# Node tables stored from 128 partitions into tensors of 3200 rows, with the first buffers' free signals given earlier

## The edit

The three table tensors get 128 x 25 = 3200 rows instead of 3125, and every part is stored from 128 partitions instead of 125. The rows 3125 to 3199 are read by no index. Partitions 96 to 127 of the tile `tab` are zeroed once by ScalarE (ACT) at the start of the kernel. The fourteen increments with which DVE frees the first buffers of all stages stand ahead of the block that prepares the counting tables, not behind it. The store of the output goes through the same `node_view`; it keeps 3125 rows and 125 partitions.

```diff
-        T128 = dram("table128", (N_NODES, 128))
-        T128A = dram("table128a", (N_NODES, 128))
-        T64 = dram("table64", (N_NODES, D))
+        T128 = dram("table128", (128 * NT, 128))
+        T128A = dram("table128a", (128 * NT, 128))
+        T64 = dram("table64", (128 * NT, D))
...
         def node_view(table, part):
 
-            return table.rearrange("(p t) w -> p t w", p=NP)[:, part]
+            return table.rearrange("(p t) w -> p t w", t=NT)[:, part]
...
-                    sp.dma_start(node_view(TABLE[p], part), tab[0:NP, part, 0:w]).then_inc(tab_w[kd], 16)
+                    sp.dma_start(node_view(TABLE[p], part), tab[:, part, 0:w]).then_inc(tab_w[kd], 16)
                     if p == 6:
-                        sp.dma_start(node_view(T128A, part), rows_of(0)[:, part]).then_inc(tab_w[kd], 16)
+                        sp.dma_start(node_view(T128A, part), all_rows_of(0)[:, part]).then_inc(tab_w[kd], 16)
...
             act.dma_start(src_rows, src_seq.rearrange("b p k -> b (p k)")).then_inc(src_in, 16)
+            nc.scalar.memzero(tab[96:128])
             act.wait_ge(inited, 1)
...
-                    act.dma_start(node_view(T128, slice(t0, t0 + m)), tab[0:NP, t0:t0 + m]).then_inc(tab_w[0], 16)
+                    act.dma_start(node_view(T128, slice(t0, t0 + m)), tab[:, t0:t0 + m]).then_inc(tab_w[0], 16)
...
+            v.engine_nop().then_inc(scanned[0], FREE)
+            v.engine_nop().then_inc(scanned[1], FREE)
...
+            v.engine_nop().then_inc(windowed, FREE)
+            v.engine_nop().then_inc(summed, FREE)
+            v.engine_nop().then_inc(pick_red, FREE)
+
             pairs = [a.rearrange("p (i k) -> p i k", k=GROUPED) for a in (dstf, scr, brow[0:1, :])]
...
             v.engine_nop().then_inc(cnt_prep, 1)
 
-            v.engine_nop().then_inc(scanned[0], FREE)
-            v.engine_nop().then_inc(scanned[1], FREE)
...
-            v.engine_nop().then_inc(windowed, FREE)
-            v.engine_nop().then_inc(summed, FREE)
-            v.engine_nop().then_inc(pick_red, FREE)
             v.engine_nop().then_inc(inited, 1)
```

More of the change, by code:

```diff
@@ L1618, in _ @@
                 TT(tab[0:NP, part, 64:128], h[0:NP, part], bc(dinv2[0:NP, part, 1], D), ALU.mult).then_inc(tab_ready[0], 1)
+            v.engine_nop().then_inc(scanned[0], FREE)
+            v.engine_nop().then_inc(scanned[1], FREE)
+            v.engine_nop().then_inc(back[0], FREE)
+            v.engine_nop().then_inc(back[1], FREE)
+            v.engine_nop().then_inc(evac[0], FREE)
+            v.engine_nop().then_inc(evac[1], FREE)
+            v.engine_nop().then_inc(transposed[0], FREE)
+            v.engine_nop().then_inc(transposed[1], FREE)
+            v.engine_nop().then_inc(m_ready, FREE)
+            v.engine_nop().then_inc(counted, FREE)
+            v.engine_nop().then_inc(pick_evac, FREE)
+            v.engine_nop().then_inc(windowed, FREE)
+            v.engine_nop().then_inc(summed, FREE)
+            v.engine_nop().then_inc(pick_red, FREE)
             pairs = [a.rearrange("p (i k) -> p i k", k=GROUPED) for a in (dstf, scr, brow[0:1, :])]
```

## The computation

```python
edge_index = jnp.stack([src, dst])
h = jnp.maximum(_layernorm(x, axis=-1), 0.0)
x = x + _L0_gnn_ref(h, edge_index, edge_weight, ...)   # h[src] * norm, summed by dst; two signs of weight
h = jnp.maximum(_layernorm(x, axis=-1), 0.0)
x = x + _L1_gnn_ref(h, edge_index)                     # three rounds of normalised sums
h = jnp.maximum(_layernorm(x, axis=-1), 0.0)
x = x + _L2_gnn_ref(h, L2_gnn_W, L2_gnn_b, src, dst)   # segment_max of h[src]
h = jnp.maximum(_layernorm(x, axis=-1), 0.0)
x = x + _L3_gnn_ref(src, dst, h, edge_attr_3, ...)     # segment softmax of w1[dst] - w2[src] + d(attr)
```

## Where the time went without the edit

| | |
|---|---|
| median of 3 runs | 4188.54 us (4184.06 to 4188.87) |
| the profiled execution's own time | 4207.26 us |
| its span | 4205.4 us |
| mean granted TensorE clock | 0.821 |
| busy: PE, DVE, POOL, ACT | 3271.4, 3060.4, 2851.1, 1909.6 us |
| gathers from the tables (line 778) | 2842 instructions, about 944 ns each |

### Profiler output for the unedited kernel

The page is one execution under the profiler, slowest core; times in us unless marked ns, Lnnn a source line. Parts: engine busy times, 40 slices in busy tenths (PEclk is TensorE's granted clock), DMA queues, the critical chain, the costliest instruction groups (busy, mean ns, idle before and its releaser), DMA issues. The chain is left out here.

```text
span 4205.4 us, 80756 instructions
## 1 busy us (share of the span) xinstructions
PE 3271.4 (78%) x23696; PEld 2411.6 (57%) x23696; DVE 3060.4 (73%) x7739; ACT 1909.6 (45%) x2411; POOL 2851.1 (68%) x2976
## 2 busy tenths in 40 slices
PE   0777877776888888888696999999857777777773
PEld 0555555554555555554496878788745555555552
DVE  8666666665777777777745878777628888888886
ACT  2577777775666666666550111111123333333331
POOL 5777777774777777777202777777657777777774
PEclk9888888997656665656698999999958888889886
DMA  3333333332222222222101333333326666666663
GB/s 90 91 98 97 100 99 100 101 101 64 66 66 67 65 66 65 65 65 68 29 2 32 87 81 88 84 86 87 79 73 177 186 190 184 184 189 186 184 186 117
DMA packets 399312, 425.08 MB, mean 101 GB/s; under 512 B 227782, under 2 KB 292515, under 8 KB 399130
## 3 DMA queue, kind: packets, MB, share of 16 engines
q0 software_dynamic: 95392, 173.06, 17.3%
q1 hardware_dynamic: 234898, 121.14, 10.4%
q10 hardware_dynamic: 68968, 130.18, 8.6%
HBM read 259.36 MB, written 164.74 MB: 101 GB/s over the span
## 5 line engine op out<-in xcount | busy, mean ns | idle before, releaser
L778 POOL DMA_INDIRECT Rg<-table,idx x2058 | 1977.3, 961 | 975.4 <-issue 939.3
L935 PE MATMUL PS<-Rg 128*64 128x40 f32 x6272 | 508.5, 272 | 113.9 <-issue 52.3
L935 PEld LDWEIGHTS PS<-Rg 128*64 128x64 f32 x6272 | 483.3, 184 | 172.1 <-issue 172.1
L778 POOL DMA_INDIRECT Z<-table128a,idx x392 | 370.0, 944 | 149.1 <-issue 140.6
L869 PE MATMUL PS<-rows,Z 125*128 125x192 bf16 x4900 | 429.5, 249 | 37.4 <-DVE Z L2061 37.4
L778 POOL DMA_INDIRECT Z<-table,idx x392 | 369.8, 943 | 119.5 <-issue 108.2
L869 PEld LDWEIGHTS PS<-rows,Z 125*128 125x128 bf16 x4900 | 406.5, 99 | 58.8 <-issue 57.9
L2061 DVE TENSOR_SCALAR Z<-Z,nidc 125x512 bf16<-125x512 f16 x1225 | 375.3, 376 | 2.1 <-DMA Z<-src_of_pe_chunks 2.1
L893 PE MATMUL PS<-Rg,hot_p 128*125 128x300 bf16 x784 | 250.5, 445 | 155.7 <-DVE Rg L1715 153.2
L1731 DVE TENSOR_TENSOR_SCAN Rg<-keep,Rg,PS 64x1024 f32<-64x1024 uint8 x98 | 229.2, 2339 | 165.1 <-PE PS L855 157.4
L945 PEld LDWEIGHTS PS<-Z 125*128 125x128 bf16 x2450 | 232.6, 105 | 179.5 <-issue 174.7
(11 more groups left out here) (332 smaller groups left out, 6339.8 us busy)
## 6 DMA issues: line engine op xcount, KB each, us to landing
states<-Z ACTq DMA_DIRECT2D x98, 768.0 KB
Rg<-table,idx POOLq DMA_INDIRECT x2058
w_at_starts<-acc SPq DMA_DIRECT2D x49, 512.0 KB
encoded_attr<-Rg ACTq DMA_DIRECT2D x98, 256.0 KB
states<-Rg ACTq DMA_DIRECT2D x98, 256.0 KB
Z<-w_at_starts SPq DMA_DIRECT2D x196, 128.0 KB
Z<-encoded_attr SPq DMA_DIRECT2D x98, 256.0 KB
keep<-keep_flags SPq DMA_DIRECT2D x98, 128.0 KB
```

The source lines that it names most:

```text
L778: nc.gpsimd.indirect_dma_start(ring[:, s, to, 0:w], None, table, bass.IndirectOffsetOnAxis(idx[:, s, k:k + 1], 0)).then_inc(gathered[kd][s ...
L935: last = nc.tensor.matmul(PS[half, s, 0:WB], rows_k, hotd[:, s, q, k, :], start=(k == 0), stop=(k == 7), skip_group_check=True)
```

## Measured

The kernel needs nearly the same time, 0.34% less.

| | before | after |
|---|---|---|
| median | 4188.54 us (7 runs, 4184.06 to 4191.05) | 4173.12 us (7 runs, 4168.14 to 4177.73) |
| ratio | | 0.9966, 95% interval 0.9955 to 0.9977 |
| span of the profiled execution | 4205.4 us | 4175.9 us |

The kernel is 15.4 us faster by the medians (0.34%); the interval reaches from 9.6 to 18.8 us. The two profiled executions differ by more, 29.5 us, so what the change does has to be read stretch by stretch.

What follows compares the result with a forecast made beforehand. The change was taken to act only where a table is stored and a pass begins, through faster stores. The terms 3 + 2 + 8 - 1 = 12 us lead from 4188.5 to about 4177 us, range 4167 to 4186 us.

Steps and rivals of the forecast that it cites:

- A store from 125 partitions runs on some five of sixteen engines, one from 128 on all: Table stores: 125 partitions use some five of sixteen engines at about 100 GB/s; 128 use all, about three times the rate.
- Pass 6 gives 8 us: Between POOL's last scatter and first gather of pass 6: nearly all of its 8.89 us idle time goes, 8 us.
- Pass 0 gives nothing: Pass 0: gathers could start near 97 instead of 107.88, but the first matmul using them follows a busy PE: 0.
- Pass 1 gives 3 us: Pass 1, where PE waits 3.42 us for the gathers: the last, smallest store lands about 3 us earlier, 3 us.
- Pass 5 gives 2 us: Pass 5: DVE's 2.10 us wait for a load queued behind the stores goes, 2 us; the gathers have slack.
- The zeroing costs 1 us: Kernel start: zeroing 32 partitions on ACT takes about 2.8 us, partly in idle time, so 1 us is lost.

Runs made afterwards that it cites:

- 127-partition store: The changed kernel storing from 126 partitions in pass 0, 127 in pass 1, 128 in pass 5, 120 and 5 in pass 6: 4215.86 us (one run).

## Review

### Why the prediction was right, and where a term was off

The forecast was 4177 us, 12 us below the kernel before, as the sum of 0 for pass 0, 3 for pass 1, 2 for pass 5, 8 for pass 6 and 1 us given back at the start. The measured median is 4173.12 us, 15.4 us less (9.6 to 18.8).

**The main cause is the number of DMA engines that a table store uses, and most of the gain that can be located lies ahead of pass 6, where the stretch from the last scatter to the first product fell from 21.1 to 12.6 us.** With every store put back to 125 partitions, and the rest of the change kept, the kernel took 4187.54 us, 0.9999 of the kernel before. With the stores of pass 6 alone from 128 partitions it took 4174.68 us, 0.9968 (0.9953 to 0.9982). The table has the lengths of stretches in the profiled executions, each the difference of two starts in the timeline (us), one execution per kernel. "Pass 6 only" and "not pass 6" say which stores are from 128 partitions, "late signals" is the change with the free signals in their old place, and "cut at 112" is the kernel before with each store in two, of 112 and 13 partitions. The last four kernels are those whose stores ahead of pass 1 are spread.

```
                                       before   all    pass 6   not     after    late    cut
                                                at 125  only    pass 6          signals  at 112
start to last write of pass 1's table  1029.7  1022.1  1021.8  1021.3  1024.1   1019.7  1025.0
last write to first product, pass 1      20.1    20.2    20.2    17.7    17.7     17.5    18.9
last write to end of layer 1           1222.6  1223.0  1221.9  1219.5  1223.2   1222.2  1223.0
end of layer 1 to first cast, pass 5     41.2    40.7    41.2    40.3    40.2     40.2    40.0
that cast to last scatter (body, 5)     829.5   816.2   817.7   813.9   815.6    815.0   821.4
last scatter to first product, pass 6    21.1    21.4    12.7    21.3    12.6     12.6    12.6
that product to first node row (body)  1016.1  1015.1  1015.5  1015.9  1015.2   1015.8  1015.8
```

The end of layer 1 is the start of its residual add, the first cast of pass 5 turns PE's first products into the next operand on ACT, and the first node row is POOL's first gather behind pass 6.

1. *A store from 125 partitions runs on some five of sixteen engines, one from 128 on all.* Right, though it had been read only from a busy share of 0.2 to 0.3, and the rate rose about fourfold where three times had been expected. Stores from 127 partitions moved 25 to 27 GB/s, from 125 about 100, from 126 about 300 and from 128 about 400 GB/s, in the order of 1, 5, 14 and 16, the largest divisors up to 16. The same bytes cut into 112 and 13 partitions took 4174.73 us (0.9962 of the kernel before), with no padding at all. The Trainium skill states this rule in "DMA: Bandwidth & Descriptors", section "Why a DMA increments its semaphore by 16 and not by 1": a DMA is given the largest number of engines up to 16 that divides the slowest dimension, and 127 partitions go to one engine. The trace agrees: 127 partitions ran at 25 to 27 GB/s, the lowest of the four rates.

2. *Pass 6 gives 8 us, because POOL waits 8.89 us for the tables after its last scatter.* Right. The wait is gone and the first product comes 8.5 us sooner, in every kernel whose pass 6 stores are spread; its body is the same to 1 us, so nothing is given back.

3. *Pass 0 gives nothing, though the gathers start 11 us sooner.* Right: moving the signals and starting the gathers early bought nothing that can be measured. The gathers began at 96.51 instead of 107.88 us; then POOL stood still until a buffer came free. Rows from the timeline of the kernel after:

```profile
122.27 3.82 PE L945 MATMUL PS<-Z 125*128 125x198 bf16 x25
...
128.63 0.94 POOL L778 DMA_INDIRECT Rg<-table,idx  x1 [14.54 <-PE PS L935]
```

   It went on at 128.63 us, against 128.52 before, with 14.54 us of idle time where 3.23 us had been. The two full buffers waited for PE, which multiplies DVE's masks (line 945) up to its first product with gathered rows at 126.02 us. With the free signals put back in their old place the kernel took 4172.5 us, no slower than with them moved.

4. *Pass 1 gives 3 us.* The wait went as forecast, but its worth at the end isn't shown. POOL's first gather came 3.0 us sooner after the table's last write (3.6 us behind it instead of 6.6) and PE's first product 2.4 us sooner. The stretch from that write to the end of layer 1 is 1221.9 to 1223.0 us in the three kernels that store pass 1 from 125 partitions and 1219.5 to 1223.2 us in the four others: the executions differ among themselves by more than the gain. A large delay is passed on: with the 127-partition store the gathers of pass 1 came 50.5 us later than after the change and the stretch grew by 43.6 us.

5. *Pass 5 gives 2 us.* About half of it. The 2.10 us for which DVE waited for its load are gone, but the first fifty matmuls behind it took 7.05 instead of 5.97 us, and the cast behind them gained 1.0 us. PE had been idle for 35.4 us ahead of them (37.4 before) and ran them at a granted clock of 0.50 (1.2 GHz) for the first 5.7 us or so, before the change for the first 3.5 us, and then at the full 2.4 GHz. Over all kernels of the table the cast comes 40.7 to 41.2 us after the end of layer 1 with stores from 125 partitions and 40.0 to 40.3 us with the others, 0.4 to 1.2 us sooner.

6. *The zeroing costs 1 us.* It costs nothing that a trace shows. It took 2.87 us on ACT and held the index search back by 0.20 us, 6.80 to 7.00 us, but by POOL's first scalar gather, 46.89 us before and 46.81 us after, that had been made up. The last of these gathers did begin 0.9 us later, at 82.82 instead of 81.88 us; in the kernel with the stores cut at 112, which zeroes nothing, it began at 82.94 us.

What can be located sums to 8.5 for pass 6, 0.4 to 1.2 for pass 5 and at most the 2.4 us of pass 1: 9 to 12 us. The medians say 15.4, with the near end of the interval at 9.6 us; against the 26 further runs of the kernel before (4187.2 us) they say 14.1. The 3 to 6 us between the located sum and 15.4 are not attributed. With all stores but those of pass 6 from 128 partitions the kernel took 4181.24 us, 0.9985 (0.9974 to 0.9996), so passes 0, 1 and 5 are worth something, 2 us or more together; no stretch shows more than is said above. The forecast's 12 us fit the located part in part by luck: 1 us too much in pass 5 and 1 us charged for a zeroing that cost nothing cancel, and the term of pass 1 is unproven.

The difference between the spans of the two first traces, 29.5 us, is mostly not the change. 5.6 us of it lie ahead of the last write of pass 1's table, a stretch that varies from 1019.7 to 1025.0 us among the other kernels of the table whatever their stores. Another 13.9 us lie in the body of pass 5, 829.5 against 815.6 us, but with all stores back at 125 partitions that body took 816.2 us. Two windows of the kernel before (us, busy time of each engine, granted clock, DMA share, GB/s), and the same two, counted from the pass's start, of the kernel with 125 partitions put back:

```profile
2400.00:2500.00 100.00, 90.75 (x862) 76.73 (x860) 74.20 (x163) 12.78 (x24) 75.68 (x74) 0.95 0.32 79
...
2700.00:2800.00 100.00, 94.55 (x887) 79.80 (x885) 74.45 (x166) 12.78 (x24) 77.14 (x76) 0.95 0.34 83
```

```profile
2393.00:2493.00 100.00, 93.90 (x908) 79.54 (x906) 79.70 (x176) 13.85 (x26) 73.54 (x78) 0.98 0.35 85
...
2693.00:2793.00 100.00, 95.81 (x922) 81.27 (x922) 80.42 (x178) 14.44 (x27) 75.61 (x81) 0.98 0.38 87
```

At a granted clock of 0.95 instead of 0.98 the first did 862 and 887 matmuls, the second 908 and 922. That is one execution against another, and not the change.

### What to carry to other kernels

Where the DMA engines' mean busy share stands at 0.2 to 0.3 while a store is nearly the only traffic, as here, look at the partition count of the transfer, and try cutting it at a multiple of 16 (112 and 13 here) before padding tensors and zeroing rows; both gave the same time. Then count only the stores that somebody waits for after everything else is done: of the stores ahead of four passes, which landed about three or four times as fast, those of one pass were worth 8.5 us in their stretch and those of the other three 2 to 6 us together by the medians (4174.68 against 4173.12 us, and 4181.24 against 4187.54 us), and gathers that start 11 us sooner into two buffers are worth nothing where the consumer isn't ready.

### What was not expected of the hardware

The rate isn't monotonic in the partition count: 126 partitions moved about 300 GB/s and 127 only 25 to 27 GB/s, so one more partition made the store some eleven times as slow. A store from 127 partitions also held SyncE's own queue: from the first issue of pass 1's stores to the end of the third 37.60 us passed, against 11.46 us in the changed kernel, most of it spent waiting for the table's parts to be written. The loads issued behind them began 26.9 us after the table's last write instead of 0.8 us (1046.39 - 1019.46 and 1024.86 - 1024.07).
